# A graph and expert layer on one core: three superblocks of edges for four, prior sums added in PSUM, destinations broadcast in two transfers

## What was changed

Blocks 0 to 5, 6 to 12 and 13 to 19 form three superblocks, and rows are gathered and normalised in five batches. Triangles are of 21, 28 and 28 blocks. The gathered prior sums are added to the products in PSUM by a product with the identity; all sums are copied out by ACT. The nodes' inverse root of the degree is a reciprocal and a table root, corrected by one Newton step; the edges' keeps POOL's `pow`. `dst_bc` is broadcast in two transfers, the second once the first batch's rows have landed, and the graph weights `wn` are loaded after it. The loads of `w1` and `w2`, and the split of `w1`, stand later in the order; the buffers are arranged anew.

```diff
-    K = 5
-    NS = NB // K
+    SUPER = ((0, 6), (6, 13), (13, 20))
+    NS = len(SUPER)
+    BATCH = ((0, 6), (6, 9), (9, 13), (13, 17), (17, 20))
...
 SP:
-            sp.dma_start(dst_bc[0:P, :], dst.rearrange("(a e) -> a e", a=1).to_broadcast((P, NE))).then_inc(bc_in, 16)
+            first_cols = SUPER[0][1] * P
+            sp.dma_start(dst_bc[0:P, 0:first_cols], dst[0:first_cols].rearrange("(a e) -> a e", a=1).to_broadcast((P, first_cols))).then_inc(bc_in, 16)
-            sp.dma_start(wn[:, :, :], gnn_w.rearrange("(c p) i -> p c i", p=128)).then_inc(w_in, 16)
...
+            sp.wait_ge(xe_in[0], 16 * (BATCH[0][1] - BATCH[0][0]))
+            sp.dma_start(dst_bc[0:P, first_cols:NE],
+                         dst[first_cols:NE].rearrange("(a e) -> a e", a=1).to_broadcast((P, NE - first_cols))).then_inc(bc_rest_in, 16)
+            sp.dma_start(wn[:, :, :], gnn_w.rearrange("(c p) i -> p c i", p=128)).then_inc(w_in, 16)
...
             def first():
+                write_sums(0)
+                sp.wait_ge(e_summed, SUPER[0][1])
+                load(0)
+                write_sums(1)
+                sp.wait_ge(e_summed, SUPER[1][1])
+                load(1)
+                load(2)
                 sp.wait_ge(w1_clear, 1)
...
-                for s in range(NS - 1):
-                    write_sums(s)
-                    sp.wait_ge(e_summed, K * (s + 1))
-                    load(s)
+                write_sums(2)
                 sp.wait_ge(main_free, 1)
+                sp.wait_ge(u_in, 16 * J)
                 sp.dma_start(w2_n[:, 0:MC, :], re_w2.rearrange("(m a) f d -> (a f) m d", m=MC)).then_inc(w2_in, 16)
...
 POOL:
-            def dis_quarter(n):
-                cols = slice(n * NB, (n + 1) * NB)
-                gp.tensor_tensor(dis[0:P, cols], degree[0:P, cols], neg_half[0:P, :], ALU.pow).then_inc(dis_ready, 1)
+            def edge_rstd(n):
+
+                start, end = BATCH[n]
+                pool.wait_ge(e_var, n + 1)
+                gp.tensor_tensor(e_sc[0:P, 1, start:end], e_sc[0:P, 0, start:end], neg_half[0:P, start:end], ALU.pow).then_inc(e_root, 1)
...
-            for b in range(3 * K):
+            for b in range(13):
                 gather_edges(b)
-            edge_scalars(0)
-            for b in range(3 * K, NB):
+            edge_rstd(0)
+            for b in range(13, NB):
                 gather_edges(b)
-            edge_scalars(1)
-            clear_prior(1)
+            edge_rstd(1)
+            gather_prior(1, 0, 3)
+            edge_rstd(2)
+            gather_prior(1, 3, 7)
+            gp.memset(sums_a[0:P, :, :], 0.0).then_inc(a_cleared, 1)
+            edge_rstd(3)
+            edge_rstd(4)
+            pool.wait_ge(deg_src_ready, 2 * len(BATCH))
             gp.tensor_tensor(dis_src[0:P, :], deg_src[0:P, :], neg_half[0:P, :], ALU.pow).then_inc(dis_src_ready, 1)
...
+            gather_prior(2, 0, 7)
...
 ACT:
+            def scaled_high(b):
+
+                act.wait_ge(e_scalars, 1)
+                sc.activation(high_home(b), edge_rows(b), ACT.Identity,
+                              bias=e_sc[0:P, 2, b:b + 1], scale=e_sc[0:P, 1, b:b + 1]).then_inc(e_split_hi, 1)
+            def sum_out(s, i):
+                act.wait_ge(e_summed, SUPER[s][0] + i + 1)
+                sc.activation(sums[s][0:P, i, :], ps[0:P, sum_bank(s, i), :], ACT.Copy).then_inc(sum_ready, 1)
+            sc.activation(dis_root[0:P, :], inv_deg[0:P, :], ACT.Sqrt).then_inc(dis_rooted, 1)
...
             def first():
                 scale1(0)
+                for j in range(J):
+                    z_hi(0, j)
+                act.wait_ge(w1_in, 16 * 2 * KC)
+                act.wait_ge(gate_in, 1)
+                act.wait_ge(s_summed, 1)
+                sc.activation(w1_hi[:, :, :, :], w1_n[:, :, :, :], ACT.Copy).then_inc(w_hi, 1)
...
 DVE:
-            def edge_add(s):
-                for i in range(K):
-                    dve.wait_ge(prior_in[i], 16 * s)
-                    dve.wait_ge(e_summed, K * s + i + 1)
-                    v.tensor_tensor(sums[0:P, s % 2, i, :], ps[0:P, i, :], sums[0:P, s % 2, i, :], ALU.add).then_inc(sum_ready, 1)
+            def first_normed(b):
+                dve.wait_ge(e_scalars, 1)
+                v.tensor_scalar(sums_a[0:P, b, :], edge_rows(b), e_sc[0:P, 1, b:b + 1], e_sc[0:P, 2, b:b + 1],
+                                ALU.mult, ALU.add).then_inc(e_normed0, 1)
...
             def first():
                 add_edges(0)
                 for j in range(J):
                     z_low(0, j)
+                dve.wait_ge(w_hi, KC + 1)
+                v.tensor_tensor(w1_lo[:, :, :, :], w1_n[:, :, :, :], f32(w1_hi[:, :, :, :]), ALU.subtract).then_inc(w_lo, 1)
...
 PE:
+            def sum_prior(s, i):
+
+                pe.wait_ge(prior_in[i], 16 * s)
+                t.matmul(ps[0:P, sum_bank(s, i), :], ident[0:P, 0:P], sums[s][0:P, i, :], start=False, stop=True).then_inc(e_summed, 1)
```

More of the change, by code:

```diff
@@ L277, in gnn_moe, with sum_bank, sums_before, prior_cols @@
         W_BANK = [6, 7, 6, 7]
+        AT_BANK = [3, 4, 5, 6, 7, 3, 6, 7, 3, 6]
+        LOOK = 4
+        def sum_bank(s, i):
+            return i % (5 if s == NS - 1 else 4)
+        def sums_before(s, i):
+            order = [(s2, i2) for s2 in range(NS) for i2 in range(SUPER[s2][1] - SUPER[s2][0])]
+            same_bank = [n + 1 for n, (s2, i2) in enumerate(order) if (s2, i2) < (s, i) and sum_bank(s2, i2) == sum_bank(s, i)]
+            return same_bank[-1] if same_bank else 0
+        def prior_cols(i):
+            return (6, i * T) if i < 5 else (7, (i - 5) * T)
         def after(eng, semaphore, value):
@@ L294, in low_edge_rows, with same_cols, batch_of @@
             return low_rows[b // J][0:P, b % J, :]
-        def same_cols(i, i2):
-            at = (i * K - i * (i - 1) // 2 + i2 - i) * P
+        def same_cols(s, i, i2):
+            size = SUPER[s][1] - SUPER[s][0]
+            at = (i * size - i * (i - 1) // 2 + i2 - i) * P
             return slice(at, at + P)
+        def batch_of(b):
+            return [n for n, (start, end) in enumerate(BATCH) if start <= b < end][0]
         def passes(hi_l, lo_l, hi_r, lo_r):
@@ L482, in dis_quarter, with gather_prior @@
-            def dis_quarter(n):
-                cols = slice(n * NB, (n + 1) * NB)
-                gp.tensor_tensor(dis[0:P, cols], degree[0:P, cols], neg_half[0:P, :], ALU.pow).then_inc(dis_ready, 1)
+                                      bounds_check=N - 1, oob_is_err=False).then_inc(xe_in[batch_of(b)], 16)
+            def gather_prior(s, i0, i1):
+                start, end = SUPER[s]
+                if s == 1:
+                    pool.wait_ge(b_cleared, 1)
+                else:
+                    pool.wait_ge(a_cleared, 1)
+                pool.wait_ge(prior_rows, 5 * s)
+                pool.wait_ge(table_in, TABLE_IN[s])
+                for i in range(i0, i1):
+                    gp.indirect_dma_start(sums[s][0:P, i, :], None, table[0:start * P, :],
+                                          bass.IndirectOffsetOnAxis(prior_row[0:P, start + i:start + i + 1], 0),
+                                          bounds_check=start * P - 1, oob_is_err=False).then_inc(prior_in[i], 16)
@@ L605, in turn_evacuate, with high_home @@
                 sc.activation(at[0:P, cols], ps[0:P, bank, 0:GN], ACT.Copy).then_inc(at_ready, 1)
-            def normalise(s):
-                act.wait_ge(e_scalars, 5 * (s + 1))
-                for b in range(K * s, K * (s + 1)):
-                    sc.activation(edge_rows(b), edge_rows(b), ACT.Identity,
-                                  bias=e_sc[0:P, 4, b:b + 1], scale=e_sc[0:P, 2, b:b + 1]).then_inc(e_normed, 1)
-            def high(s):
-                if s >= 2:
-                    act.wait_ge(e_summed, K * (s - 1))
-                for b in range(K * s, K * (s + 1)):
-                    act.wait_ge(e_normed, b + 1)
-                    sc.activation(e_hi[0:P, s % 2, b - K * s, :], edge_rows(b), ACT.Copy).then_inc(e_split_hi, 1)
+            def high_home(b):
+                s = [n for n, (start, end) in enumerate(SUPER) if start <= b < end][0]
+                return e_hi[s][0:P, b - SUPER[s][0], :]
@@ new lines, in high @@
+            def high(b):
+                act.wait_ge(e_normed, b - BATCH[0][1] + 1)
+                if b >= SUPER[2][0]:
+                    act.wait_ge(e_summed, SUPER[0][1])
+                sc.activation(high_home(b), edge_rows(b), ACT.Copy).then_inc(e_split_hi, 1)
+            def sum_out(s, i):
+                act.wait_ge(e_summed, SUPER[s][0] + i + 1)
+                sc.activation(sums[s][0:P, i, :], ps[0:P, sum_bank(s, i), :], ACT.Copy).then_inc(sum_ready, 1)
+            act.wait_ge(consts, 10)
@@ L624, in _ @@
             for n in range(5, 10):
-                turn_evacuate(n, 5 + (n - 5) % 3)
-            normalise(0)
-            high(0)
-            normalise(1)
-            for i in range(K):
-                act.wait_ge(e_summed, i + 1)
```

(191 more changed lines are left out.)

347 lines of the change are left out of this document (163 added, 184 removed).

## The computation

```python
row = concat(src, loops); col = concat(dst, loops)
deg = segment_sum(ones, row, n); dis = rsqrt(deg)
h = layernorm(x) @ W.T + b
x = x + relu(segment_sum((dis[row] * dis[col])[:, None] * h[row], col, n))
y = layernorm(x)
gate = softmax(y @ gate_w.T); top_v, top_i = top_k(gate, 4); top_v = softmax(top_v)
x = x + sum_e combine[:, e] * (gelu(y @ w1[e] + b1[e]) @ w2[e] + b2[e]) \
      + mean_j (gelu(y @ sw1[j] + sb1[j]) @ sw2[j] + sb2[j])
```

## Baseline

| | before |
|---|---|
| median of 3 runs | 943.27 us |
| profiled execution, its own time | 944.22 us |
| its span | 942.5 us |
| PE busy | 868.8 us (92%) |
| DVE busy | 763.0 us (81%) |
| ACT busy | 419.4 us (45%) |
| POOL busy | 382.2 us (41%) |

### One profiled run, no edit

The page is one execution under the profiler, slowest core; times in us unless marked ns, Lnnn a source line. Parts: engine busy times, 40 slices in busy tenths (PEclk is TensorE's granted clock), DMA queues, the critical chain, the costliest instruction groups (busy, mean ns, idle before and its releaser), DMA issues.

```text
span 942.5 us, 12343 instructions
## 1 busy us (share of the span) xinstructions
PE 868.8 (92%) x3936; PEld 706.6 (75%) x3936; DVE 763.0 (81%) x1695; ACT 419.4 (45%) x716; POOL 382.2 (41%) x665
## 2 busy tenths in 40 slices
PE   5366469989999999999999999999999999999998
PEld 4256357867888888888888888888788888888776
DVE  6767978769788897988979889798897988877663
ACT  3273334544445444454444544445444454443431
POOL 8889686354342343423334244242442424110000
PEclk9587869999999999999999999999999999999999
DMA  6865432127344353443525435254362533321302
GB/s 164 177 155 138 142 81 49 44 68 164 93 113 130 73 150 83 122 121 80 150 66 143 121 74 155 59 150 112 80 154 66 147 97 93 104 64 53 89 13 75
DMA packets 74904, 99.22 MB, mean 105 GB/s; under 512 B 44083, under 2 KB 44083, under 8 KB 69840
## 3 DMA queue, kind: packets, MB, share of 16 engines
q1 hardware_dynamic: 49080, 89.01, 37.0%
q0 software_dynamic: 25760, 9.42, 5.0%
HBM read 55.06 MB, written 25.60 MB: 86 GB/s over the span
## 4 chain that ended last, share of the span: by engine, by line
PE 81%; DVE 7%; POOL 5%; issue 4%; DMA 1%; SPq 1%; ACT 0%; POOLq 0%; DVEq 0%
PE ps L1512 27%; PE ps L1550 22%; PE ps L1474 22%; PE ps L1543 4%; POOL x_tile L449 2%; PE ps L1569 2%; PE ps L1402 1%; SPq L345 1%; PE ps L1480 1%; PE ps L1558 1%; DVE z_tile L1058 1%; DVE blocks L1070 1%; PE ps L1448 1%; DVE same L880 1%; DVE st L1049 1%
## 5 line engine op out<-in xcount | busy, mean ns | idle before, releaser
L510 POOL TENSOR_TENSOR sc<-st 125x4 f32<-125x4 f32 x40 | 8.4, 211 | 343.4 <-DVE st L1049 188.4
L1550 PE MATMUL ps<-w_lo,h_hi 128*125 128x512 f32 x320 | 126.3, 395 | 0.0
L1550 PE MATMUL ps<-w_hi,h_hi 128*125 128x512 f32 x320 | 126.0, 394 | 0.0
L1550 PE MATMUL ps<-w_hi,h_lo 128*125 128x512 f32 x320 | 126.0, 394 | 0.0
L1512 PE MATMUL ps<-xT_hi,w_hi 128*128 128x500 f32 x380 | 108.2, 398 | 4.9 <-issue 3.1
L1117 DVE TENSOR_TENSOR x_tile<-ps,x_tile 125x512 f32<-125x512 f32 x80 | 54.3, 682 | 70.9 <-PE ps L1550 69.1
L536 POOL DMA_INDIRECT u_tile<-edge_sums,table_row x76 | 98.9, 1302 | 29.7 <-issue 21.2
L680 ACT ACTIVATE xn_tile<-x_tile,sc 125x512 f32<-125x512 f32 x80 | 58.7, 806 | 107.3 <-POOL sc L563 95.8
L1512 PE MATMUL ps<-xT_hi,w_lo 128*128 128x500 f32 x380 | 102.9, 393 | 0.0
L717 ACT ACTIVATE h_hi<-hid 128x500 fp32r<-128x500 f32 x80 | 48.5, 626 | 121.9 <-DVE hid L1122 121.9
L1512 PE MATMUL ps<-xT_lo,w_hi 128*128 128x500 f32 x380 | 101.3, 388 | 0.0
(11 more groups left out here) (215 smaller groups left out, 1779.1 us busy)
## 6 DMA issues: line engine op xcount, KB each, us to landing
xn_tile<-blocks SPq DMA_DIRECT2D x304, 64.0 KB, 2.0
x_tile<-in_x SPq DMA_DIRECT2D x20, 896.0 KB
z_tile<-blocks SPq DMA_DIRECT2D x272, 64.0 KB
out<-x_tile SPq DMA_DIRECT2D x19, 896.0 KB
edge_sums<-sums SPq DMA_DIRECT2D x4, 672.0 KB
x_tile<-in_x SPq DMA_DIRECT2D x20, 104.0 KB
out<-x_tile SPq DMA_DIRECT2D x19, 104.0 KB
edge_sums<-sums SPq DMA_DIRECT2D x4, 448.0 KB
```

What stands on the lines that cost most here:

```text
L1550: op = t.matmul(ps[0:P, ffn2_bank(g, j), :], lhs[:, m, j * P:(j + 1) * P], rhs[:, m, :], start=False, stop=m == MC - 1 and n == 2)
```

## Forecast, written ahead of the run

Edge stage taken as bound before 190 us: gains 7, 8, 3 and 6 us less 10 us give 14 us; 2 us more for a table write, less 3 us for late weights, 13 us: 930 us, range 920 to 940.

## Measured

The edit cost 3.2% of the run time.

The changed kernel takes 973.61 us (median of 4 runs, 972.42 to 974.68) against 943.12 us: a ratio of 1.032, with a 95% interval of 1.030 to 1.034. It is 30.5 us slower.

A forecast was written before the change was run, and what follows sets the result against it.

The forecast's parts named there:

- the first fetch of edge sums for the nodes 16 us earlier: End of the edge stage: fetch at about 100 us instead of 115.87 us, including 2 us for one table write fewer.
- The edge stage bounds the first 190 us: Before about 190 us the edge stage holds everything up; an earlier end should shorten the kernel nearly one for one.
- The start: First products at about 36 us instead of 41.92 us, through fewer POOL steps and a one-pass high part: 6 us gained.
- one of three rounds through DRAM: Edge stage: one round's wait for gathered rows and its pick go, 8 us gained; the triangle's products counted separately.
- inverse roots taken off POOL: Edge stage: one of two POOL root columns goes, the rest by root and Newton step on ACT and DVE; 7 us gained.
- all larger triangles: Edge sums on PE: triangles of 21, 28 and 28 blocks instead of four of 15 add 34 products, 10 us lost.
- the additions "become PE products and ACT copies": DVE's 15 additions of 0.69 us, 10 us in all, move to PE and ACT; 3 us gained on the path.
- the split of the first layer's weights moves behind the fetch: After the first fetch for the nodes: 2,560 columns split late on DVE, 3 us lost.
- The slower side: Strongest way to a slower kernel: low clock, serialised gathers and late weights, about 948 us; slower by over 0.2% given 0.11.
- gathers that stand behind late writes: Slower case, edge stage: the single ring of prior gathers of seven rows serialises behind late writes, 6 us lost.
- late weights: Slower case, after the fetch: late weights hold the first node groups for 5 us.
- the clock as a cause of its own: Slower case, PE: the clock stays low through the longer product runs, 7 us more.

The follow-up runs named there:

- a kernel with other edits: Changed kernel with third root ahead of prior gathers, third comparison earlier, prior sums added by DVE, broadcast and graph weights transferred at the start: 958.94 us.

## Afterwards

### Why the prediction was wrong

The forecast was 930 us: the first fetch of edge sums for the nodes 16 us earlier, less 3 us for weights that come late. The kernel took 973.6 us, with that fetch 21 us later.

**What was right.** The edge stage bounds the first 190 us, and time there goes to the end nearly one for one: 21.1 us at the fetch and 6.7 us behind it make 27.8 of the 28.1 us by which the span grew. The start was right as well: the first products came at 34.6 us (forecast 36), 7.3 us earlier than before.

**The step that failed: "one of three rounds through DRAM" falls away, 8 us.** The forecast added up durations of instructions that the change removes and took each superblock to follow the one before at once. But the two rounds that are left take 72.6 us, from the first superblock's first product to the last one's, where three took 56.4 us. The second superblock started its products at 70.5 us, 24 us after the first had ended; in the kernel before it followed 4 us after. Each engine works through its queue in order, and the change put instructions that nobody waits for ahead of ones that all wait for. POOL had to issue three gathers of prior sums, which waited for a table write, before it took one root of 1.06 us; DVE stood idle for 8.63 us behind that root, with the comparison for the second superblock next in its queue. The third comparison, 4.7 us, stood on DVE behind a wait for the second superblock's sums that it did not need. This order is the main cause: with the root put ahead of the gathers 9.2 us came back, and with the third comparison also put ahead of that wait 14.5 of the 30.5 us. The Trainium skill, page PSUM — Partial Sum Buffer, section Engine vs sequencer instructions, says that the queues of ScalarE, VectorE and GpSimdE "are strict FIFO"; the trace agrees, with those 8.63 us. With the order mended, the additions back on DVE and the transfers at the start, the two rounds took 50.3 us, so the round less was then worth 6.1 us, the larger triangles of the first two superblocks included.

**A term mis-sized: inverse roots taken off POOL, 7 us.** Free of them, POOL sat idle for 9.9 us ahead of the gathers, until the first table write had landed. The trace of before could have told it: there the first write's last transfer was issued at 55.7 us and landed at about 59.5 us (an estimate, by the 3.8 us from the last write's issue at 111.8 us to its landing, which released POOL at 115.6 us), and POOL issued its first gather at 61.0 us. Without the roots it could have started that gather some 1.5 us earlier, not 7. That is read from the traces; no run put the roots back.

**A term left out: the last superblock's stretch.** From its first product to the fetch 29.9 us passed, against 17.5 us in the kernel before, and still 28.3 us in the kernel with all four parts mended. There 56 products stand for 30; 26 more are 6.0 us at 0.23 us each. Another 4.3 us are 40 small products (with the edges' norms, `b_norm`), which in the kernel before ran ahead of this stretch, from 90.1 to 94.6 us, and now run inside it. The forecast had 10 us for all larger triangles, but nothing for those 40. That is read from the traces; no run moved them.

**A term with the wrong sign: the additions "become PE products and ACT copies", 3 us gained.** A product of an f32 block with the identity holds PE for 0.87 to 0.90 us, while DVE's addition, which copies the sum out of PSUM as well, takes 0.68 us on an engine that was busy for only 10.8 of the 25 us from 75 us on. With 14 such products given back to DVE alone, the kernel was 8.3 us nearer to before. The forecast booked the gain on DVE and gave these products no price on PE at all; even the 0.23 us of a product whose operands are fp32r would have been too low.

**A term left out: the transfers.** The second broadcast and the graph weights, 1.9 MB, went out at 24 us, among the gathers and the first table write, where before they went out at the start. The write took 7.85 us; with both transfers at the start it took 4.42 us, and the kernel was 4.6 us nearer to before.

**A term mis-sized, and put on the wrong weights: "the split of the first layer's weights moves behind the fetch", 3 us.** The way from the fetch to the experts' first product grew by 6.7 us. Moving the first layer's split earlier changed nothing (958.92 against 958.94 us, on a kernel with other edits). Moving the second layer's split to where ACT and DVE had room, alone, brought the kernel 4.8 us nearer to before; its trace shows 2.3 us of that on this way, and the rest is not placed.

**The slower side.** It was given 11% and 948 us. It named gathers that stand behind late writes (6 us), which comes near to POOL's 9.9 us of waiting, and late weights, but no order of instructions on an engine, and the clock as a cause of its own. The granted clock did fall, to a mean of 0.53 of full speed from 50 to 75 us (0.78 before), but there PE stood idle for 18.9 us, from 48.6 to 67.5 us, and the fall came with the wait. Behind it the clock was at 0.50 of full speed from 67.5 to 74.9 us; the kernel before, after 12.0 us of idle PE, had the same 0.50 from 77.7 to 84.3 us. So the clock is no difference between the two.

**How the parts add up.** Alone, order, additions, transfers and the second layer's split gave back 14.5, 8.3, 4.6 and 4.8 us, 32.2 us, each known to some 2.4 us. The first three together gave only 15.0 us, since DVE's additions then stood behind the comparison moved ahead of them and PE waited 6.58 us for a free bank. With the comparison put between the additions, and the second layer's split moved too, the kernel took 947.3 us and 27.1 us were back. In that form the fetch starts 2.8 us earlier than in the kernel before (113.1 against 115.9 us), and the way behind it is still 5.3 us longer (48.8 against 43.4 us); why wasn't settled. With the order mended and additions and transfers as before, what is left of the rebuild is thus worth about 3 us at the fetch: 7.5 us by the start and 6.1 us by the rounds, less 10.8 us in the last superblock's stretch.

### What to carry to other kernels

A change that reorders several engines is not costed by adding up what it removes: write down for each engine the instruction that all others wait for next, and see what stands ahead of it in that engine's queue, and what that in turn waits for. Adding a gathered block in PSUM by an f32 identity product costs PE nearly four fp32r products (0.87 to 0.90 against 0.23 us); leave it to an engine that must copy the sum out anyway. After several orders are mended at once, look at the trace again: two mends, each good alone, can stand in each other's way.

### What the runs showed of the hardware

The lower clock followed the waits. With order, additions and transfers edited together PE stood idle for 6.58 us; its next products started 0.43 us apart (78.00, 78.43, 78.86 us), at a granted clock of 0.50 of full speed, and from 81.83 us on 0.23 us apart, at 1.00. With the comparison put between the additions PE did not stand idle so long, the clock was 1.00, and the same 36 products took 8.63 instead of 10.81 us, so the wait of 6.6 us cost 2.2 us more by the clock. The Trainium skill, page TensorE: Matmul & The Clock Gate, section Wait — 56ns, not 53.3ns?, gives 426.7 ns from start to start for 512 columns at 1.2 GHz and 215.7 ns at 2.4 GHz. The trace agrees at the lower clock, with 0.43 us; at the higher it has 0.23 us, somewhat more than the page.

Transfers of rows into `x_tile` in the first 90 us, gathers above all, took 8.7 us from issue to landing in the median and 21.3 us at most, with the 1.9 MB among them, against 6.1 and 8.6 us in the kernel before.
